# Edge marks as one broadcast comparison each on VectorE, and takes behind values in one-pair slots, in a graph network kernel

### Which function is being tuned?

```python
N, E, D = 3125, 100000, 128          # src, dst: E indices below N, sorted by dst

# layer 0: attention over the edges
k = conv(x[src], edge_attr, edge_sh, Wk...)      # E x 64
v = conv(x[src], edge_attr, edge_sh, Wv...)      # E x 128
alpha = einsum('ehq,qk,ehk->eh', q[dst], Wdot, k)
attn  = segment_softmax(alpha, dst)
out   = segment_sum(attn[..., None] * v, dst, N) @ Wout
x = layernorm(x + out)

# layer 1: three rounds of
agg = segment_sum(x[src], dst, N)                # = A @ x, A the adjacency matrix of counts
h = relu(relu((x + agg) @ W1 + b1) @ W2 + b2)
x = batchnorm(h)
# and a layernorm of the residual at the end
```

### What does the change do?

The marks of a pair become two `tensor_tensor` comparisons, one for `ohl` (4 groups of 126 columns, 125 padded by one) and one for `ohp` (4 groups of 250), for both values of k, in bf16. The tables of places and pair numbers hold each number twice in bf16, in the memory that held it once in f32, so each of the 8 copies that fill them becomes two; the comparison repeats the two neighbours along a row. `places` leaves ScalarE. `ohl` gets memory of its own. With the flag set, the rest of odd pairs is stored by the sync engine, not ScalarE. In one-pair slots `take0` stands behind `values` and `take1` behind `scores`.

```diff
-        iota_pair = sb("iota_pair", [128, PW], F16)
+        iota_pair = sb("iota_pair", [128, PW], BF16)
...
-        loA, pairA = (mark_mem[0:P, c:c + JA * SA].rearrange("p (s j) -> p s j", j=JA) for c in (SA, SA + JA * SA))
+        lo_twice, pair_twice = (mark_mem[0:P, c:c + JA * SA].bitcast(BF16).rearrange("p (s j d) -> p s j d", j=JA, d=2) for c in (SA, SA + JA * SA))
...
+        ohl = sb("ohl", [P, 2, 2 * JA, PL], BF16)
...
-            def puts(m, k):
-                sp.wait_ge(s_narrowed, m + 3)
...
+            def puts(pairs):
+                for m, k, seen in pairs:
+                    if k == 0:
+                        sp.wait_ge(s_narrowed, m + 3)
+                        sp.sem_inc(s_pad, 1)
+                        w = windows_of(m)
+                        for t in range(2):
+                            put(w[t], k, t)
                 with sp.If(over_sp["reg"]):
...
+                    for m, k, seen in pairs:
+                        w = windows_of(m)
+                        sp.wait_ge(s_dropped, m + 1)
+                        sp.sem_inc(s_pad, 1)
+                        for t in range(2):
+                            put_rest(w[t], k, t)
                 sp.sem_inc(s_pad, 1)
...
@@ ScalarE: puts() without its If, and no places
-                with act.If(over):
-                    act.wait_ge(s_dropped, m + 1)
-                    act.sem_inc(s_pad, 1)
-                    for t in range(2):
-                        put_rest(w[t], k, t)
-                act.sem_inc(s_pad, 1)
...
-            def places(m, k, seen):
-                act.wait_ge(s_counted, m + 1)
-                for t in range(2):
-                    for j in range(JA):
-                        off = act.activation(away[:, t, j, :], iota_p[0:P, :], ACT.Abs, bias=loA[:, bass.ds(2 * m + t, 1), j], scale=-1.0)
-                off.then_inc(s_away, 1)
-                act.wait_ge(s_away, seen + 1)
-                act.activation(ohl[:, k, :, :, :].rearrange("p t j c -> p (t j c)"), away[:, :, :, :].rearrange("p t j c -> p (t j c)"), ACT.Relu,
-                               bias=one_col[0:P, 0:1], scale=-1.0).then_inc(s_placed, 1)
...
@@ TensorE: count()
                 pe.wait_ge(s_marked, m + 1)
-                if k == 1:
-                    pe.wait_ge(s_placed, seen + 1)
                 pe.wait_ge(s_taken, m + 2)
...
@@ VectorE
+            def twice(row, n):
+                return row[0:P, :].rearrange("p (c d) -> p c d", d=2).unsqueeze(1).to_broadcast([P, 2 * JA, n // 2, 2])
+
+            def numbers(of, m, n):
+                return of[:, bass.ds(2 * m, 2), :, :].rearrange("p t j d -> p (t j) d").unsqueeze(2).to_broadcast([P, 2 * JA, n // 2, 2])
+
             def mark(m, k):
                 dve.wait_ge(s_counted, m + 1)
-                for t in range(2):
-                    for j in range(JA):
-                        if k == 0:
-                            dve.tensor_scalar(ohl[:, k, t, j, :], iota_p[0:P, :], loA[:, bass.ds(2 * m + t, 1), j], None, ALU.is_equal)
-                        oh_pair = dve.tensor_scalar(ohp[:, k, t, j, :], iota_pair[0:P, :], pairA[:, bass.ds(2 * m + t, 1), j], None, ALU.is_equal)
-                oh_pair.then_inc(s_marked, 1)
+                dve.tensor_tensor(ohl[:, k, :, :].rearrange("p g (c d) -> p g c d", d=2), twice(iota_pair[:, 0:PL], PL), numbers(lo_twice, m, PL), ALU.is_equal)
+                dve.tensor_tensor(ohp[:, k, :, :].rearrange("p g (c d) -> p g c d", d=2), twice(iota_pair[:, :], PW), numbers(pair_twice, m, PW),
+                                  ALU.is_equal).then_inc(s_marked, 1)
...
                 m, k, seen = pairs[0]
-                take0(m, k)
-                dve.wait_ge(s_radc, done(g))
-                keys(q, g, 0)
-                take1(m, k)
-                keys(q, g, 1)
-                values(i, q)
-                c = chunk_of(g)
-                for m, k, seen in pairs[1:]:
+                if len(pairs) == 1:
+                    dve.wait_ge(s_radc, done(g))
+                    keys(q, g, 0)
+                    keys(q, g, 1)
+                    values(i, q)
+                    c = chunk_of(g)
                     take0(m, k)
-                scores(g, c)
-                for m, k, seen in pairs[1:]:
+                    scores(g, c)
+                    take1(m, k)
+                else:
+                    take0(m, k)
+                    dve.wait_ge(s_radc, done(g))
+                    keys(q, g, 0)
+                    take1(m, k)
+                    keys(q, g, 1)
+                    values(i, q)
+                    c = chunk_of(g)
+                    m, k, seen = pairs[1]
+                    take0(m, k)
+                    scores(g, c)
                     take1(m, k)
                 add_scores(g, c)
```

More of the change, by code:

```diff
@@ L59, in gnn @@
     PW = NB * WA
+    PL = P + P % 2
     GW = 500 // WA
@@ L126, in gnn @@
         eps = sb("eps", [128, 1])
-        one_col = sb("one_col", [128, 1])
         first_dst = sb("first_dst", [1, NCA], I32)
@@ L174, in gnn @@
         keep_row, junk_row, late_row = (bufP[0:1, 4900 + 2 * SA * n:4900 + 2 * SA * (n + 1)].bitcast(F32) for n in range(3))
-        away = sb("away", [P, 2, JA, P], BF16)
+        ohl = sb("ohl", [P, 2, 2 * JA, PL], BF16)
         q_tail = bufP[:, 9600 - (SB - NC - 1) * QP * DK:9600].rearrange("p (s c) -> p s c", c=QP * DK)
@@ L194, in gnn @@
         h2T = bufR[:, 2 * N:3 * N]
-        ohl = bufR[0:P, 0:500].bitcast(BF16).rearrange("p (k t j c) -> p k t j c", k=2, t=2, j=JA)
-        ohp = bufR[0:P, 500:1500].bitcast(BF16).rearrange("p (k t j c) -> p k t j c", k=2, t=2, j=JA)
+        ohp = bufR[0:P, 500:1500].bitcast(BF16).rearrange("p (k g c) -> p k g c", k=2, g=2 * JA)
         dl = bufR[:, 1500:2000].bitcast(BF16).rearrange("p (k e) -> p k e", k=2)
@@ L265, in gnn @@
         s_gated, s_values, s_k, s_qk, s_alpha = (sem(n) for n in ("s_gated", "s_values", "s_k", "s_qk", "s_alpha"))
-        s_cnt0, s_away, s_placed, s_marked, s_counted, s_taken, s_narrowed, s_dropped = (sem(n) for n in ("s_cnt0", "s_away", "s_placed", "s_marked", "s_counted", "s_taken", "s_narrowed", "s_dropped"))
+        s_cnt0, s_marked, s_counted, s_taken, s_narrowed, s_dropped = (sem(n) for n in ("s_cnt0", "s_marked", "s_counted", "s_taken", "s_narrowed", "s_dropped"))
         s_adj_st, s_adj_res_st = ([sem(f"{n}{k}") for k in range(2)] for n in ("s_adj_st", "s_adj_res_st"))
@@ L404, in put_rest @@
                 sp.dma_start(adj_res[:, bass.ds(w, 1), :].rearrange("p o c -> p (o c)"), cnt_res_rows[:, k, t, :]).then_inc(s_adj_res_st[k], 16)
-            def puts(m, k):
-                sp.wait_ge(s_narrowed, m + 3)
-                sp.sem_inc(s_pad, 1)
-                w = windows_of(m)
-                for t in range(2):
-                    put(w[t], k, t)
-                with sp.If(over_sp["reg"]):
-                    sp.wait_ge(s_dropped, m + 1)
-                    sp.sem_inc(s_pad, 1)
-                    for t in range(2):
-                        put_rest(w[t], k, t)
+            def puts(pairs):
[6 more added lines that the diff above has]
+                            put(w[t], k, t)
+                with sp.If(over_sp["reg"]):
+                    for m, k, seen in pairs:
[4 more added lines that the diff above has]
+                            put_rest(w[t], k, t)
                 sp.sem_inc(s_pad, 1)
@@ L471, in slot @@
                 next_loads(i, q, g)
-                for m, k, seen in pairs:
-                    if k == 0:
-                        puts(m, k)
+                if pairs:
+                    puts(pairs)
                 next_row(i, q, g)
@@ L509, in _ @@
             with sp.If(over_sp["reg"]):
+                for m, k, seen in one_pair(IT - 1, 1):
+                    w = windows_of(m)
+                    sp.wait_ge(s_dropped, m + 1)
+                    sp.sem_inc(s_pad, 1)
+                    for t in range(2):
+                        put_rest(w[t], k, t)
                 for k in range(2):
@@ L704, in _ @@
             act.sem_inc(s_narrowed, 2)
-            act.wait_ge(s_flag, 1)
-            over = act.value_load(flag_i[0:1, 0:1], min_val=0, max_val=1)
             def windows_of(m):
@@ L713, in put @@
                 act.dma_start(adj[:, bass.ds(w, 1), :].rearrange("p o c -> p (o c)"), cnt_bf_rows[:, k, t, :]).then_inc(s_adj_st[k], 16)
-            def put_rest(w, k, t):
-                act.dma_start(adj_res[:, bass.ds(w, 1), :].rearrange("p o c -> p (o c)"), cnt_res_rows[:, k, t, :]).then_inc(s_adj_res_st[k], 16)
             def puts(m, k):
@@ L734, in narrow, with slot @@
                 act.copy(cnt_bf[:, k, :, :], cnt[:, k, :, :]).then_inc(s_narrowed, 1)
-            def places(m, k, seen):
-                act.wait_ge(s_counted, m + 1)
-                for t in range(2):
-                    for j in range(JA):
-                        off = act.activation(away[:, t, j, :], iota_p[0:P, :], ACT.Abs, bias=loA[:, bass.ds(2 * m + t, 1), j], scale=-1.0)
```

(44 more changed lines are left out.)

### Where does the old version spend its time?

The page is one execution under the profiler, slowest core; times in us unless marked ns, Lnnn a source line. Parts: engine busy times, 40 slices in busy tenths (PEclk is TensorE's granted clock), DMA queues, the critical chain, the costliest instruction groups (busy, mean ns, idle before and its releaser), DMA issues.

```text
span 2601.2 us, 73299 instructions
## 1 busy us (share of the span) xinstructions
PE 2094.8 (81%) x15819; PEld 1683.0 (65%) x15819; DVE 1911.8 (73%) x5706; ACT 1352.2 (52%) x3011; POOL 1448.7 (56%) x1459
## 2 busy tenths in 40 slices
PE   3158888888888888888888888865599987989895
PEld 2147777777777777777777777755477774444443
DVE  4669999999999999999998777757777774020204
ACT  1048888888888888888887666631200002010101
POOL 4347777777777777777777777720388880000000
PEclk9569999999999999999999999985699998999897
DMA  3445555555555555555555444443377763434331
GB/s 71 48 98 130 133 133 130 130 131 134 132 134 133 132 132 133 134 130 131 136 129 132 116 114 113 117 132 55 111 224 225 224 187 143 161 149 161 140 158 38
DMA packets 392944, 344.16 MB, mean 132 GB/s; under 512 B 284525, under 2 KB 322353, under 8 KB 390192
## 3 DMA queue, kind: packets, MB, share of 16 engines
q1 hardware_dynamic: 250303, 234.58, 32.7%
q0 software_dynamic: 69056, 54.09, 9.0%
q10 hardware_dynamic: 73520, 54.66, 7.3%
HBM read 236.91 MB, written 105.21 MB: 132 GB/s over the span
## 4 chain that ended last, share of the span: by engine, by line
DVE 32%; PE 29%; issue 20%; DVEq 13%; POOL 2%; DMA 1%; ACT 1%; SPq 1%; ACTq 0%; POOLq 0%
PE bank L1113 12%; PE bank L991 7%; DVE bufR L1376 6%; DVE bufR L1388 4%; DVE bufR L1375 4%; DVEq L1557 3%; DVE qk L1358 3%; PE bank L979 2%; DVEq L1376 2%; DVE bufP L1554 2%; PE bank L981 2%; DVE bufA L1338 1%; DVEq L1375 1%; DVE bufR L1383 1%; POOL bufA L583 1%
## 5 line engine op out<-in xcount | busy, mean ns | idle before, releaser
L593 POOL DMA_INDIRECT xg<-in_x_dram,idx_slot x800 | 978.5, 1223 | 419.7 <-PE bank L961 268.0
L979 PE MATMUL bank<-W2c,bufA 128*125 128x192 f32 x1600 | 411.2, 340 | 25.5 <-DVE bufP L1343 24.1
L1376 DVE TENSOR_SCALAR bufR<-iota_pair,mark_mem 125x250 bf16<-125x250 f16 x1424 | 387.8, 315 | 0.0
L991 PE MATMUL bank<-bufR 125*125 125x250 bf16 x1424 | 229.5, 283 | 193.5 <-DVE bufR L1376 106.4
L981 PE MATMUL bank<-Wlv,bufA 128*125 128x128 f32 x1600 | 359.3, 307 | 0.0
L991 PEld LDWEIGHTS bank<-bufR 125*125 125x125 bf16 x1424 | 147.7, 136 | 248.9 <-issue 143.3
L979 PEld LDWEIGHTS bank<-W2c,bufA 128*125 128x125 f32 x1600 | 260.0, 196 | 70.5 <-issue 48.7
L980 PEld LDWEIGHTS bank<-Wlk,bufA 128*125 128x125 f32 x1600 | 292.8, 195 | 0.0
L1079 PE MATMUL bank<-bufA 125*125 125x136 f32 x1792 | 260.4, 290 | 22.1 <-DVE bufP L1554 16.8
L980 PE MATMUL bank<-Wlk,bufA 128*125 128x64 f32 x1600 | 270.6, 252 | 0.0
L636 POOL TENSOR_TENSOR bufA<-bufR,alpha_em 125x544 f32<-125x544 f32 x224 | 247.5, 1111 | 31.5 <-PE bank L1079 21.0
(11 more groups left out here) (232 smaller groups left out, 3945.5 us busy)
## 6 DMA issues: line engine op xcount, KB each, us to landing
v_table<-bufP SPq DMA_DIRECT2D x200, 272.0 KB
bufR<-v_table SPq DMA_DIRECT2D x116, 272.0 KB, 3.0
bufR<-v_table ACTq DMA_DIRECT2D x108, 272.0 KB, 3.0
alpha_em<-adj SPq DMA_DIRECT2D x9, 3125.0 KB, 9.8
bufA<-adj SPq DMA_DIRECT2D x9, 3125.0 KB, 9.9
bufR<-local_dst SPq DMA_DIRECT2D x204, 125.0 KB
adj<-bufR SPq DMA_DIRECT2D x358, 62.5 KB
adj<-bufR ACTq DMA_DIRECT2D x356, 62.5 KB
```

What stands on the lines that cost most here:

```text
L593: pool.indirect_dma_start(xg[:, q * G + j, :], None, x, bass.IndirectOffsetOnAxis(ap=idx_slot[:, q, j:j + 1], axis=0)).then_inc(s_x_rows[q ...
L979: pe.matmul(pair_bank(j // 2)[:, j % 2, 0:DK + D], lhsT=hidT[:, q, e], rhs=W2c[:, :], start=True, stop=True)
L991: mm = pe.matmul(bank[4][0:P, t * PW:(t + 1) * PW], lhsT=ohl[:, k, t, j, :], rhs=ohp[:, k, t, j, :], start=(j == 0), stop=(j == JA - 1))
L1376: oh_pair = dve.tensor_scalar(ohp[:, k, t, j, :], iota_pair[0:P, :], pairA[:, bass.ds(2 * m + t, 1), j], None, ALU.is_equal)
```

### How fast was the old version?

| | before |
|---|---|
| time, median of 3 | 2600.02 us (2594.71 to 2604.07) |
| profiled execution: time / span | 2603.01 us / 2601.2 us |
| mean granted TensorE clock | 0.925 of full speed |
| busy: TensorE / VectorE / ScalarE / GpSimd | 2094.8 / 1911.8 / 1352.2 / 1448.7 us |

### What did the forecast say?

The prediction took VectorE to set the two-pair slots before the change and TensorE to bind after it. Its sum was 2600 - 78 - 26 + 3, about 2500 us, 8 in 10 between 2445 and 2590.

### Faster or slower?

Run time went down by 5.0%.

The changed kernel takes 2470.36 us (median of 4, 2466.55 to 2473.8), the kernel before 2602.05 us beside it: ratio 0.9498, 95% interval 0.9471 to 0.9525. The profiled execution has a span of 2470.0 us after 2601.2 us, at a mean granted clock of 0.932 after 0.925.

The account below looks back on a forecast made before the run.

Parts of the forecast that it names:

- The rate of the comparisons: VectorE's marks: paired two-byte operands at twice the f32 rate, an estimated 0.9 us a pair, 1.8 us for two.
- The rival: Marks at one element a cycle: about 1.7 us a pair, two-pair slots 0.7 us longer, about 2690 us; slower 0.16.
- The gain of a two-pair slot: 156 two-pair slots: first count starts right after the transposes, saving 0.5 us a slot, 78 us.
- That TensorE binds then: Two-pair slots: with VectorE saving nearly 0.9 us a slot, almost gapless TensorE sets the pace, limiting the gain to 0.5 us.
- The one-pair slots: 44 one-pair slots: values ahead of the takes no longer wait for the count, 0.6 us each, 26 us.
- Setup: Ahead of the slots: eight more small copies add about 3 us.

### Why was the prediction right, and which of its sizes were off?

The main cause of the outcome: VectorE set the two-pair slots with twelve short mark operations, 2.69 us of a slot of 7.7 us, and four long comparisons, at 0.6 ns an element, do the same in 1.90 us. TensorE, which waited for VectorE twice in each of these slots, could start its first count 0.59 us sooner. With the marks changed and the order of the takes left as it was, the kernel took 2459.95 us, as fast as the whole change at 2470.36 and 142 us under the kernel before; with the same comparisons made to read each number once, at 1.1 ns an element, it took 2757.38 us in its one run.

**The rate of the comparisons: right.** The forecast took 0.9 us for a pair if neighbours in pairs run at twice the rate of the f32 products, and called that open. Measured are 0.33 and 0.60 us from start to start, 0.93 us a pair. The Trainium skill, "VectorE: DVE Perf Modes", section "Mode 2×_1P — pack two bf16 into one 32-bit read", asks for 16-bit operands with step ±1 on 4-byte boundaries if two results are to come in a cycle. The trace agrees as to the step: with the inner pair 1000 elements take 0.67 us, and with one operand standing still along the row 1.19 us; no run varies the type or the boundary.

**The rival: real, and mis-sized.** The other side was that the comparisons run at one element a step: 1.7 us a pair and about 2690 us in all. The run that reads each number once shows the 1.70 us (0.60 and 1.10), but two-pair slots of 8.85 us, 1.0 us and not 0.7 us longer than before, one-pair slots of 7.74 us, no shorter than before, and 2757 us. On average the marks of a two-pair slot took 3.48 us after 2.65, and TensorE's clock fell more often (0.91 after 0.99; the slots without a fall took 8.68 us).

**The gain of a two-pair slot: undersized.** The forecast took 0.5 us a slot, 78 us, because TensorE would bind once its wait of 0.57 us ahead of the first count was gone. Measured are 0.68 us, 105 us, nearly all of what the marks became shorter by (2.65 to 1.91 us on average). That first wait was worth more than its idle time: from the start of the transposes to the start of the first count it was 1.17 us on average before and 0.57 after, 0.59 us less. TensorE's waits in the two-pair stretch, first before (200 to 1380 us, 150 slots), then after (200 to 1280 us, 151 slots):

```profile
PE bank L991 <- DVE bufR L1376: 86.7, 142, 1.1
PE bank L991 <- DVE bufR L1388: 85.4, 150, 0.9
```

```profile
PE bank L968 <- DVE bufR L1369: 37.5, 141, 0.6
PE bank L976 <- ACT bufR L684: 22.7, 82, 1.2
PE bank L968 <- DVE bufR L1357: 7.3, 37, 0.5
```

The wait for the marks goes from 0.58 to 0.05 us a slot. The wait of the second count for the takes of the first pair falls as well, from 0.57 to 0.25 us, but gives nothing: the query products between the two counts start later behind the first (0.82 after 0.53 us), partly by a new wait for ScalarE's copies, 0.15 us a slot, and from the first count to the second it is 1.92 us after 1.94. The last 0.08 us lie between the second count and the next transposes. About half of them, as an estimate, are the clock's: in eight slots before, TensorE's granted clock fell to its lower level, and these took 8.60 us on average where the others took 7.81; after, it never fell there.

**That TensorE binds then: not shown as such.** TensorE has few gaps left in the two-pair stretch (busy 1004 of 1080 us), but VectorE has fewer (1059 of 1080), and GpSimd needs some 6.8 us a slot for four gathers and two small operations. With VectorE's odd marks cut by 0.33 us the two-pair slots stayed at 7.20 us and VectorE waited for the count instead; with a quarter of the gathers left out they were 7.15 us; with less of TensorE and of the odd marks 7.12 us; with less of TensorE and of the even marks single slots reached 6.65 us, but GpSimd, its gathers lengthened to 1293 ns, had next to nothing to spare, and the average stayed at 7.16 us. The runs fit three rounds of nearly one length, so that easing one or two of them gives at most 0.08 us. That all three together would give it was not tried, so this much stays an argument.

**The one-pair slots: the right sum by luck.** The forecast took the moved takes to give 26 us, with TensorE filling most of the rest of the slot. The slots gave 27 us, 7.74 to 7.11 us. But the order alone, in the kernel before, was worth 49 us (2553.07 us, slots of 6.78 us), the marks alone brought these slots to 6.84 us, and both together only to 7.11. The moved takes alone did what the forecast wanted of them: TensorE's wait for the values ahead of its products, 24.1 us over these slots before, was 0.3 us. The forecast left out that the clock would come back with it (0.94 before, 1.00 with the moved takes alone, 0.99 in the change), which by an estimate is about half of the 27 us. What is left in each case is GpSimd, not TensorE: with a quarter of its gathers left out the slots fell to 6.38 us. And together the two edits bring VectorE's marks to where GpSimd subtracts (668 ns and not 434) and gathers, which costs GpSimd's round 0.3 us. So the new order of the takes gave nothing in this change; by the slots it cost some 12 us, less than the times can tell apart for certain.

**Setup: nearly nothing.** The eight more copies were put at 3 us; the first two-pair slots start about 1 us later, and from run to run that start lies anywhere between 176 and 185 us, so no run shows this term.

### What carries over to other kernels?

Many short operations with a scalar operand can cost more than one long operation on two tensors, if both operands can be given in 16 bits with neighbours side by side; a number that is to be broadcast is stored twice for that, and the rate is checked with the number read once. Before the gain of a faster engine is written down, look at the engine that waits for it from start to start of its steps and not at its idle time alone: one wait was worth more than its idle time here, and what another lost was taken back by a later start. List the length of each other engine's round as well, for the next of them ends the gain, and the granted clock of TensorE in the stretch, which was higher here where TensorE waited less. Two edits that each free the same slots don't add, and the second can move an operation into a collision: time each alone.

### What did the runs show of the hardware that was not expected?

VectorE and GpSimd lengthen each other when they overlap. In the one-pair slots of the change GpSimd's subtraction of 125x128 f32 took 668 ns on average under VectorE's two-tensor comparisons, and 434 ns in the run where it did not meet them; the comparison of 1000 elements took 0.90 us there and 0.67 us alone, and gathers that began in it 1.44 us and not 1.22. The Trainium skill, "SBUF — State Buffer", section "Who interferes with whom", says that a VectorE instruction with two SBUF inputs contends with a GpSimd instruction that reads SBUF; the subtraction agrees. The same section of the Trainium skill infers that descriptor generation needs the write interface, of which such a comparison takes nothing; the gathers of 1.44 us in these rows are longer all the same. A gather also reads its row numbers (`idx_slot`), and no run tells which of its parts was held up.

It shows in the two-pair slots too. After the change they mostly come in a pattern of four, 6.92, 7.28, 6.97 and 7.40 us. In the slots of 7.28 us VectorE's one-hot of the destinations (L1328) begins 0.6 us into a gather and takes 0.66 us; where it begins later than 1 us into one it takes 0.34.
